# One semaphore for the eight row gathers of a batch in a one-core graph network kernel

## The chip, the cores and the metric

The kernel runs on one core of one Trainium2 chip. The metric is the device time of one execution in microseconds; the time of a kernel is the median of its runs. Engines are named as in the profile: PE (TensorE), PEld (its weight loads), DVE (VectorE), ACT (ScalarE), POOL (GpSimd), SP (the engine that issues most loads and stores).

## What is computed

A graph of 12,500 nodes with 128 features and 212,500 edges, sorted by target node (`dst`), goes through four layers, each followed by a residual sum and a layer norm. The reference, cut to what matters:

```python
# 1 attention over the edges of each target, 8 heads of 16
h = x @ W_in + b_in;  q, k, v = h @ Wq + bq, h @ Wk + bk, h @ Wv + bv
attn = softmax over the edges of one target of sum_d(q[dst] * k[src])
x = layernorm(x + segment_sum(attn * v[src], dst))
# 2 weighted sum
scale = edge_attr_8.sum(1) * edge_attr_64.sum(1)
x = layernorm(x + segment_sum(x[src] * scale, dst))
# 3 maximum of differences
max_diff = segment_max(x[dst] - x[src], dst)
x = layernorm(x + relu(concat(x, max_diff) @ W + b))
# 4 two graph convolutions with degree norm, relu between them
x = layernorm(x + conv(relu(conv(x, W1, b1)), W2, b2))
```

## The kernel before

The edges are cut into 1664 tiles of 128 and these into 208 batches of eight. Five passes run one after the other over all 208 batches: attention (`attention`), the weighted sum (`sum_layer` with `w_` names), the maximum (`min_layer`, `m_` names) and the two convolutions (`sum_layer`, `c_` names). In each pass POOL fetches, for each tile, the 128 rows that `src` names from a table in HBM with one indirect DMA (`gather_rows`, L364): 8320 gathers in all, 1664 a pass. The rows land in a ring of 32 slots, four batches deep. Before a batch POOL waits for the indices (`idx_loaded`) and for the consumer to be done with the batch four before (`released`, L360). Each of the 32 slots has its own semaphore `gathered[slot]`, which a landed gather raises by 16.

The consumers wait slot by slot:

- in the attention DVE multiplies keys and queries (`prod`, L467) in two halves of four tiles, after four waits for each half (L465). The rest of a DVE step is two reductions (L484), the copy of `total` (L497), the one-hot matrix of targets (`mark_targets`, L352), the products with v (L520), a forward and a backward scan of 8 x 1024 (L529, L538) and small updates (L546 to L567). PE follows with transposes and the products L607, then L624, for which L497 waits;
- in the weighted sum ACT scales each tile (L1074) when its slot has landed, and PE multiplies it with the one-hot matrix (L1098);
- in the convolutions PE multiplies the gathered tile itself (L1098), one wait and one product of two matmul passes a tile;
- in the maximum PE transposes each tile (L1191), four into a bank, and DVE scans each bank (L1170).

In the sum passes a DVE step is: in the weighted one two sums of edge attributes and a product (L1041, L1042, L1045), then the one-hot matrix L352 of this batch, which waits for the products of the batch two before, then the eight additions of the batch before into `acc` (L1060), four from each of two banks. Since DVE works in program order, the L352 that follows the additions of a batch starts when these are done. In the maximum a step is: additions (L1158), two scans (L1170), L352. One step in four also carries parts of a `PairStage`, which turns 256 finished nodes and normalises them. After the last batch of a pass the last pair stages run, and the next pass starts behind a barrier, since it gathers from the table that this one wrote.

Of the kernel before, what the change touches and what calls it, by code (L numbers as in the profile page):

```python
# [34 lines left out]
RING = 32  # L35
# [15 lines left out]
def wait(engine, sem, value):  # L51

    if not isinstance(value, int) or value > 0:
        engine.wait_ge(sem, value)  # L54
# [21 lines left out]
class Memory:  # L76


    def __init__(self, nc, ctx):
        self.nc, self.ctx = nc, ctx  # L80
        self.acc = self.sb("acc", [P, NP])
        self.den = self.sb("den", [HEADS + 1, NP])
        self.rel = self.sb("rel", [P, TILES], BF)
        self.rel_end = self.sb("rel_end", [P, TILES], BF)
        self.base = self.sb("base", [1, TILES], I32)
        self.tight = self.sb("tight", [1, BATCHES], I32)
        self.regular = self.sb("regular", [1, 1], I32)
        self.iota = self.sb("iota", [P, P])
        self.ident = self.sb("ident", [P, P])
        self.ones = self.sb("ones", [P, P])  # L90

        self.count, self.mask, self.dinv = (self.sb(name, [P, NP // P]) for name in ("count", "mask", "dinv"))
        self.expand = self.sb("expand", [HEADS, P])
        self.idx = self.sb("idx", [P, RING], I32)
        self.bank = [ctx.enter_context(nc.psum_tensor(f"bank{i}", [P, 512], FP)) for i in range(8)]
        self.gathered = [self.sem(f"gathered{i}") for i in range(RING)]
        self.idx_loaded = [self.sem(f"idx_loaded{i}") for i in range(4)]
        self.q_dram = nc.dram_tensor("q_rows", [NP, D], FP, kind="Internal").ap()
        self.kv_dram = nc.dram_tensor("kv_rows", [NP, 2 * D], FP, kind="Internal").ap()
        self.rows_dram = [nc.dram_tensor(f"rows{i}", [PAIRS * PAIR if i else NP, D], FP, kind="Internal").ap() for i in range(5)]  # L100
        self.start_neg = nc.dram_tensor("start_neg", [1, TILES * P], BF, kind="Internal").ap()
        self.end_neg = nc.dram_tensor("end_neg", [1, TILES * P], BF, kind="Internal").ap()
        self.start_pos = nc.dram_tensor("start_pos", [1, TILES * P], BF, kind="Internal").ap()
        self.gather_steps = self.sem("gather_steps")
        self.gather_rounds = 0
# [249 lines left out]
def gather_rows(nc, mem, pool, table, ring, steps, released, released_per_step, rounds):  # L355


    def gather(s, i, m, on):
        pool.wait_ge(mem.idx_loaded[m], 16 * (rounds + i + 1))
        wait(pool, released, released_per_step * (s - 3))  # L360
        pool.sem_inc(mem.gather_steps, 1)  # L361
        for k in range(8):
            slot = 8 * m + k
            pool.indirect_dma_start(ring[:, slot, :], None, table,  # L364
                                    bass.IndirectOffsetOnAxis(ap=mem.idx[:, slot:slot + 1], axis=0)
                                    ).then_inc(mem.gathered[slot], 16)

    pipeline(pool, steps, 0, 4, gather)

# [7 lines left out]
def attention(nc, mem, src_tiles):  # L377
# [10 lines left out]
    rounds = mem.gather_rounds  # L388
    mem.gather_rounds += TILES // RING
    wide = D + HEADS + 1  # L390
    with ExitStack() as ctx:
# [60 lines left out]
        def _(dve):  # L452
# [4 lines left out]
            def batch(s, i, m, on):  # L457
                m1, m2, m3 = (m - 1) % 4, (m - 2) % 4, (m - 3) % 4
                if on(1):
                    for g in range(2):  # L460

                        q, slot = 2 * (s - 1) + g, 8 * m1 + 4 * g
                        dve.wait_ge(qe_ready, q + 1)
                        for k in range(4):
                            dve.wait_ge(mem.gathered[slot + k], 16 * (rounds + i + 1 - int(m < 1)))  # L465
                        wait(dve, score_ready, q - 1)
                        nc.vector.tensor_tensor(prod[:, g, :].rearrange("e (k f) -> e k f", k=4), kv[:, slot:slot + 4, 0:D],  # L467
                                                ps_q[g][:, :].rearrange("e (k f) -> e k f", k=4), ALU.mult).then_inc(prod_ready, 1)
# [518 lines left out]
def sum_layer(nc, mem, name, table, src_tiles, stage, attr64=None, attr8=None):  # L987


    rounds = mem.gather_rounds  # L990
    mem.gather_rounds += TILES // RING
    weighted = attr64 is not None
    with ExitStack() as ctx:  # L993
# [71 lines left out]
        @block.scalar  # L1065
        def _(act):
            def scale(s, i, m, on):
                if on(0) and weighted:
                    act.wait_ge(weight_ready, s + 1)
                    for k in range(8):  # L1070
                        t, slot = 8 * s + k, 8 * m + k
                        act.wait_ge(mem.gathered[slot], 16 * (rounds + i + 1))
                        wait(act, sums_ready, t - 15)
                        nc.scalar.activation(scaled[:, m % 2, k, :], rows[:, slot, :], ACT.Copy,  # L1074
                                             scale=weight[:, m % 2, k:k + 1]).then_inc(scaled_ready, 1)

            pairs.prepare_scalar(act)
            run_pass(nc, mem, act, mybir.EngineType.Activation, 0, scale, pairs.scalar, pairs.last_step)
            pairs.wait_stored(act)

        @block.tensor
        def _(pe):
            def sums(s, i, m, on):
                if not on(0):
                    return
                for k in range(8):
                    t, slot, bank = 8 * s + k, 8 * m + k, m % 2 * 2 + k // 4
                    if k % 4 == 0:
                        wait(pe, added, t - 12)
                    if k == 0:  # L1090
                        pe.wait_ge(onehot_ready, s + 1)
                    if weighted:
                        pe.wait_ge(scaled_ready, t + 1)
                        source = scaled[:, m % 2, k, :]
                    else:
                        pe.wait_ge(mem.gathered[slot], 16 * (rounds + i + 1))
                        source = rows[:, slot, :]
                    nc.tensor.matmul(mem.bank[bank][:, k % 4 * P:(k % 4 + 1) * P], source, onehot[:, m % 2, k, :],  # L1098
                                     start=True, stop=True).then_inc(sums_ready, 1)

            pairs.wait_weights(pe)
            run_pass(nc, mem, pe, mybir.EngineType.PE, 0, sums, pairs.tensor, pairs.last_step, pairs_first=True)


def min_layer(nc, mem, table, src_tiles, stage):
# [5 lines left out]
    with ExitStack() as ctx:  # L1111
# [69 lines left out]
        def _(pe):  # L1181
            def step(s, i, m, on):
                if on(0):

                    for g in range(2):
                        q = 2 * s + g
                        wait(pe, minT_ready, q - 1)
                        for k in range(4):
                            slot = 8 * m + 4 * g + k
                            pe.wait_ge(mem.gathered[slot], 16 * (rounds + i + 1))  # L1190
                            last = nc.tensor.transpose(mem.bank[g][:, k * P:(k + 1) * P], rows[:, slot, :], mem.ident[:, :])  # L1191
                        last.then_inc(rowsT_ps, 1)
                if on(1):
# [253 lines left out]
```

## Time and profile before

| | |
|---|---|
| median of 3 runs | 11835.65 us (11827.82 to 11847.49) |
| the profiled execution's span | 11828.6 us |
| POOL busy | 8706.9 us, 74% of the span |
| PE busy | 7558.6 us, 64% |
| DVE busy | 6694.8 us, 57% |
| ACT busy | 1745.3 us, 15% |

POOL's busy time counts the gathers alone; 0.30 us between two gathers, in which POOL waits for nothing that the profile shows, comes on top. The five passes gather from 152 to 2955 us, 3132 to 5270, 5297 to 7456, 7512 to 9663 and 9690 to 11803. PE's granted clock is given as a share of 2.4 GHz, so 0.50 is the level of 1.2 GHz.

### The profile page before, as it was taken

The page shows a single profiled execution, that of the slowest core. Times are in us where ns is not written, and L with a number is a line of the kernel's source. Part 1 is how long each engine was busy: PE and PEld are TensorE (multiplying, and loading weights), DVE is VectorE, ACT ScalarE, POOL GpSimd, SP SyncE. Part 2 cuts the span into 40 slices and gives each one's busy share as a digit, 9 for nine tenths or more (in the row PEclk, how much of TensorE's full clock was granted, in tenths as well). Part 3 has the DMA queues.
Part 4 walks back from the last instruction along what each step waited for, and adds up shares of the span by engine and source line. Part 5 has one row for each costly group of instructions (what it writes and reads, how often), then busy time and mean ns, then how long its engine had stood idle before and what let it go on. Part 6 is the DMA issues. An engine that isn't in the chain of part 4 may idle for free. (4 is left out here: it accounts for less than half of the span.)

```text
span 11828.6 us, 151308 instructions
## 1 busy us (share of the span) xinstructions
PE 7558.6 (64%) x30901; PEld 5561.3 (47%) x30902; DVE 6694.8 (57%) x14319; ACT 1745.3 (15%) x4100; POOL 8706.9 (74%) x8330
## 2 busy tenths in 40 slices
PE   6666766666466666656666666566666656666665
PEld 4555655555333333335555555444444433444443
DVE  7888888888644444445666666433333333444444
ACT  0111111111333333321111111000000000000000
POOL 4777777777377777767777777677777767777776
PEclk8888888878555555557777777555555555555555
DMA  4333333323333333332333333222222222222222
GB/s 153 86 85 87 85 86 86 86 84 86 103 87 90 91 90 89 90 83 79 88 90 88 89 88 90 55 59 61 61 61 61 60 56 58 65 65 67 65 65 65
DMA packets 797147, 940.91 MB, mean 80 GB/s; under 512 B 341083, under 2 KB 579461, under 8 KB 796806
## 3 DMA queue, kind: packets, MB, share of 16 engines
q0 software_dynamic: 292864, 654.84, 20.8%
q1 hardware_dynamic: 437302, 250.89, 7.7%
q10 hardware_dynamic: 66640, 32.13, 0.9%
q14 instruction: 310, 2.54, 0.1%
q8 instruction: 31, 0.51, 0.0%
HBM read 845.16 MB, written 59.34 MB: 76 GB/s over the span
## 5 line engine op out<-in xcount | busy, mean ns | idle before, releaser
L364 POOL DMA_INDIRECT c_rows<-rows,idx x3328 | 3248.6, 976 | 1098.7 <-issue 956.6
L1098 PE MATMUL bank<-c_onehot,c_rows 128*128 128x128 f32 x6656 | 2610.5, 497 | 1587.8 <-DMA c_rows<-rows,idx 1428.7
L1060 DVE TENSOR_TENSOR acc<-acc,bank 128x128 f32 x4992 | 1442.6, 289 | 3682.2 <-PE bank L1098 3176.6
L1098 PEld LDWEIGHTS bank<-c_onehot,c_rows 128*128 128x128 f32 x6656 | 1664.3, 311 | 2541.5 <-DMA c_rows<-rows,idx 1952.5
L364 POOL DMA_INDIRECT kv<-kv_rows,idx x1664 | 2164.9, 1301 | 777.0 <-issue 492.6
L364 POOL DMA_INDIRECT w_rows<-rows,idx x1664 | 1630.7, 980 | 684.5 <-issue 505.9
L364 POOL DMA_INDIRECT m_rows<-rows,idx x1664 | 1650.6, 992 | 534.9 <-issue 474.8
L1098 PE MATMUL bank<-w_onehot,w_scaled 128*128 128x128 f32 x3328 | 1301.6, 500 | 837.0 <-ACT w_scaled L1074 793.7
L1098 PEld LDWEIGHTS bank<-w_onehot,w_scaled 128*128 128x128 f32 x3328 | 831.7, 311 | 1311.2 <-ACT w_scaled L1074 1259.6
L1191 PE MATMUL bank<-ident,m_rows 128*128 128x128 f32 x1664 | 470.5, 328 | 741.0 <-DMA m_rows<-rows,idx 737.8
L1074 ACT ACTIVATE w_scaled<-w_rows,w_weight 128x128 f32<-128x128 f32 x1664 | 666.7, 401 | 1437.5 <-DMA w_rows<-rows,idx 1021.3
L1170 DVE TENSOR_TENSOR_SCAN minT<-m_resets,minT,bank 128x512 f32<-128x512 bf16 x415 | 531.2, 1280 | 392.2 <-PE bank L1191 375.0
L607 PE MATMUL bank<-pv,onehot 128*128 128x137 f32 x3328 | 675.7, 381 | 120.0 <-DVE den L563 112.2
L1158 DVE TENSOR_TENSOR acc<-acc,bank 128x128 f32 x1664 | 480.7, 289 | 368.5 <-PE bank L1210 137.1
L607 PEld LDWEIGHTS bank<-pv,onehot 128*128 128x128 f32 x3328 | 619.3, 274 | 137.6 <-issue 137.6
L1191 PEld LDWEIGHTS bank<-ident,m_rows 128*128 128x128 f32 x1664 | 233.2, 148 | 950.0 <-DMA m_rows<-rows,idx 807.3
L1210 PE MATMUL bank<-lasts,mins 128*128 128x128 f32 x3328 | 627.6, 368 | 2.9 <-DVE acc L1158 2.7
L1210 PEld LDWEIGHTS bank<-lasts,mins 128*128 128x128 f32 x3328 | 624.2, 288 | 3.6 <-issue 3.6
L352 DVE TENSOR_TENSOR c_onehot<-iota,rel 128x1024 f32<-128x1024 f32 x416 | 510.9, 1229 | 23.6 <-issue 18.4
L529 DVE TENSOR_TENSOR_SCAN scan<-resets,carry,scan 8x1024 f32<-8x1024 bf16 x208 | 485.2, 2333 | 4.2 <-ACT scan L683 3.3
L653 PE MATMUL bank<-q_win,onehotT 128*128 128x128 f32 x3328 | 471.4, 301 | 14.9 <-DMA q_win<-q_rows 1.3
L538 DVE TENSOR_TENSOR_SCAN scan<-resets,scan 8x1024 f32<-8x1024 bf16 x208 | 473.9, 2278 | 7.1
(174 smaller groups left out, 7574.4 us busy)
## 6 DMA issues: line engine op xcount, KB each, us to landing
w_a<-in_attr SPq DMA_DIRECT2D x208, 256.0 KB
m_resets<-start_pos SPq DMA_DIRECT2D x208, 256.0 KB
c_rows<-rows,idx POOLq DMA_INDIRECT x3328, 2.5
kv<-kv_rows,idx POOLq DMA_INDIRECT x1664, 3.0
w_rows<-rows,idx POOLq DMA_INDIRECT x1664, 2.5
m_rows<-rows,idx POOLq DMA_INDIRECT x1664, 2.5
idx<-in_src_tiles SPq DMA_DIRECT2D x1040, 4.0 KB
q_win<-q_rows SPq DMA_DIRECT2D x208, 64.0 KB
```

Source lines behind the costliest of these rows:

```text
L352: return nc.vector.tensor_tensor(out, nodes, targets, ALU.is_equal)
L364: pool.indirect_dma_start(ring[:, slot, :], None, table, bass.IndirectOffsetOnAxis(ap=mem.idx[:, slot:slot + 1], axis=0)).then_inc(mem.gat ...
L529: nc.vector.tensor_tensor_scan(scan[:, :], resets[:, par, 0, :], scan[:, :], carry[:, 1 - par:2 - par], ALU.add, ALU.max).then_inc(forward ...
L538: nc.vector.tensor_tensor_scan(scan[:, ::-1], resets[:, par, 1, ::-1], scan[:, ::-1], -BIG, ALU.add, ALU.max).then_inc(backward_done, 1)
L607: last = nc.tensor.matmul(ps_total[:, 0:wide], onehot[:, 8 * m + k, :], pv[:, m % 2, k, :], start=(k == 0), stop=(k == 7))
L1060: nc.vector.tensor_tensor(window, window, mem.bank[bank][:, k % 4 * P:(k % 4 + 1) * P], ALU.add).then_inc(added, 1)
L1074: nc.scalar.activation(scaled[:, m % 2, k, :], rows[:, slot, :], ACT.Copy, scale=weight[:, m % 2, k:k + 1]).then_inc(scaled_ready, 1)
L1098: nc.tensor.matmul(mem.bank[bank][:, k % 4 * P:(k % 4 + 1) * P], source, onehot[:, m % 2, k, :], start=True, stop=True).then_inc(sums_read ...
L1158: nc.vector.tensor_tensor(window, window, mem.bank[4 + k // 4][:, k % 4 * P:(k % 4 + 1) * P], ALU.add).then_inc(added, 1)
L1170: nc.vector.tensor_tensor_scan(minT[:, slot, :], resets[:, m % 2, g * 512:g * 512 + 512], mem.bank[g][:, :], start, ALU.add, ALU.min).then ...
L1191: last = nc.tensor.transpose(mem.bank[g][:, k * P:(k + 1) * P], rows[:, slot, :], mem.ident[:, :])
L1210: last = nc.tensor.matmul(mem.bank[4 + g][:, k * P:(k + 1) * P], mins[:, slot, k * D:(k + 1) * D], lasts[:, m % 2, 4 * g + k, :], start=Tr ...
```

## The change

`gathered` becomes a list of four semaphores, one for each batch position m in the ring. The eight gathers of a batch raise the same one, by 16 each, 128 in all. A consumer waits once, before its first tile of the batch, for the full 128. No instruction that computes or moves data is added, taken away or put elsewhere, on any engine; POOL's and SP's programs stay as they are, with another semaphore number in the gathers. DVE waits before the first half of `prod` and no more before the second; ACT, and PE in three passes, wait before the first tile of eight.

```diff
-        self.gathered = [self.sem(f"gathered{i}") for i in range(RING)]
+        self.gathered = [self.sem(f"gathered{i}") for i in range(RING // 8)]
...
-                                    ).then_inc(mem.gathered[slot], 16)
+                                    ).then_inc(mem.gathered[m], 16)
...
                         dve.wait_ge(qe_ready, q + 1)
-                        for k in range(4):
-                            dve.wait_ge(mem.gathered[slot + k], 16 * (rounds + i + 1 - int(m < 1)))
+                        if g == 0:
+                            dve.wait_ge(mem.gathered[m1], 128 * (rounds + i + 1 - int(m < 1)))
...
                     act.wait_ge(weight_ready, s + 1)
+                    act.wait_ge(mem.gathered[m], 128 * (rounds + i + 1))
                     for k in range(8):
                         t, slot = 8 * s + k, 8 * m + k
-                        act.wait_ge(mem.gathered[slot], 16 * (rounds + i + 1))
...
-                        pe.wait_ge(mem.gathered[slot], 16 * (rounds + i + 1))
+                        if k == 0:
+                            pe.wait_ge(mem.gathered[m], 128 * (rounds + i + 1))
...
                         wait(pe, minT_ready, q - 1)
+                        if g == 0:
+                            pe.wait_ge(mem.gathered[m], 128 * (rounds + i + 1))
                         for k in range(4):
                             slot = 8 * m + 4 * g + k
-                            pe.wait_ge(mem.gathered[slot], 16 * (rounds + i + 1))
```

## Rows read from the trace of the kernel before

**Rows 1.** Windows, one per pass: length, PE, PEld, DVE, ACT, POOL busy, clock.

```profile
152.00:2955.00 2803.00, 1922.51 (x12348) 1638.38 (x12348) 2395.49 (x3489) 541.80 (x1237) 2164.91 (x1664) 0.82 0.31 86
3132.00:5270.00 2138.00, 1318.38 (x3414) 844.90 (x3414) 987.51 (x2816) 709.44 (x1799) 1630.73 (x1664) 0.50 0.33 89
5297.00:7456.00 2159.00, 1425.46 (x7320) 1212.13 (x7320) 1389.38 (x2814) 325.87 (x640) 1650.62 (x1664) 0.77 0.33 87
7512.00:9663.00 2151.00, 1370.36 (x3691) 897.48 (x3692) 801.96 (x2054) 36.29 (x92) 1643.06 (x1664) 0.50 0.23 60
9690.00:11803.00 2113.00, 1324.43 (x3415) 845.44 (x3416) 852.92 (x2330) 53.99 (x138) 1605.59 (x1664) 0.50 0.24 64
```

**Rows 2.** POOL's waits: us in total, times, longest us.

```profile
POOL kv L364 <- DVE pv L520: 144.8, 47, 4.1
...
POOL c_rows L364 <- PE bank L1098: 57.0, 187, 0.3
```

**Rows 3.** The tile kv on POOL: nanoseconds shortest, median, longest; who waited.

```profile
L364 POOL DMA_INDIRECT kv<-kv_rows,idx x1664: 942/946/2762, 152.2 to 2953.6; - x185
...
  DVE prod L467: 19.1, 6
```

**Rows 4.** Timeline, first convolution, POOL, PE and DVE: start, length, instruction, idle before.

```profile
8503.35 0.94 POOL L364 DMA_INDIRECT c_rows<-rows,idx  x1 [0.30 <-issue]
...
8505.93 0.79 PE L1098 MATMUL bank<-c_onehot,c_rows 128*128 128x128 f32 x2 [0.47 <-DMA c_rows<-rows,idx]
...
8506.86 1.54 DVE L1060 TENSOR_TENSOR acc<-acc,bank 128x128 f32 x4 [3.97 <-PE bank L1098]
...
8508.32 1.28 DVE L352 TENSOR_TENSOR c_onehot<-iota,rel 128x1024 f32<-128x1024 f32 x1
8508.34 0.94 POOL L364 DMA_INDIRECT c_rows<-rows,idx  x1 [0.30 <-issue]
```

**Rows 5.** Timeline, weighted sum, POOL and DVE.

```profile
4308.46 0.95 POOL L364 DMA_INDIRECT w_rows<-rows,idx  x1 [0.31 <-issue]
...
4309.03 1.23 DVE L352 TENSOR_TENSOR w_onehot<-iota,rel 128x1024 f32<-128x1024 f32 x1
...
4309.71 1.36 POOL L364 DMA_INDIRECT w_rows<-rows,idx  x1 [0.30 <-issue]
```

**Rows 6.** Timeline, maximum, POOL and DVE.

```profile
6409.65 1.28 DVE L1170 TENSOR_TENSOR_SCAN minT<-m_resets,minT,bank 128x512 f32<-128x512 bf16 x1 [2.44 <-PE bank L1191]
6410.29 0.94 POOL L364 DMA_INDIRECT m_rows<-rows,idx  x1 [0.30 <-issue]
...
6410.85 1.20 DVE L352 TENSOR_TENSOR lasts<-iota,rel_end 128x1024 f32<-128x1024 f32 x1
...
6411.54 1.33 POOL L364 DMA_INDIRECT m_rows<-rows,idx  x1 [0.31 <-issue]
```

**Rows 7.** Timeline, second convolution, POOL and DVE.

```profile
10614.74 0.94 POOL L364 DMA_INDIRECT c_rows<-rows,idx  x1 [0.30 <-issue]
...
10615.09 1.23 DVE L352 TENSOR_TENSOR c_onehot<-iota,rel 128x1024 f32<-128x1024 f32 x1
...
10615.99 1.15 POOL L364 DMA_INDIRECT c_rows<-rows,idx  x1 [0.31 <-issue]
```

**Rows 8.** Timeline, attention, PE: two groups of eight products in two passes each.

```profile
1456.96 4.01 PE L607 MATMUL bank<-pv,onehot 128*128 128x137 f32 x16 [0.55 <-DVE den L563]
1471.01 2.14 PE L607 MATMUL bank<-pv,onehot 128*128 128x137 f32 x16 [0.56 <-DVE den L563]
```

**Rows 9.** Waits of all engines, two of DVE's; then prod on the timeline.

```profile
DVE prod L467 <- issue: 203.2, 205, 3.8
...
DVE total L497 <- PE bank L624: 111.4, 124, 4.6
```

```profile
1523.88 1.29 DVE L467 TENSOR_TENSOR prod<-kv,bank 128x512 f32<-128x512 f32 x2 [0.17 <-issue]
```

**Rows 10.** Timeline, end of the second convolution, PE: the last tile's product.

```profile
11806.33 0.79 PE L1098 MATMUL bank<-c_onehot,c_rows 128*128 128x128 f32 x2 [0.95 <-DMA c_rows<-rows,idx]
```

## The prediction, made before the changed kernel was run

> **What bounds the kernel now.** I read the engines' busy shares first (POOL leads with 74%), then the windows of the five passes [rows 1], then what POOL waits for [rows 2], then the timeline of each pass. The reader is to see three things.
>
> POOL's gathers set the pace of the four passes behind the attention. A gather takes 0.942 us at the least [rows 3] and 0.30 us lie between two, so one starts every 1.25 us: four of them lie between 8503.35 and 8508.34 [rows 4]. A pass of 1664 gathers cannot take less than 1664 x 1.25 = 2070 us, and the four passes take 2113 to 2159 us [rows 1]. In the convolutions the wait on PE is 57.0 us in 187 pieces of 0.3 us at most [rows 2], which is only the usual gap under another name. The consumers follow: PE's product of a tile starts when the tile has landed and is over before the next lands.
>
> What a pass takes beyond 2070 us is gathers that run longer than 0.942 us. From POOL's busy time [rows 1] less 1664 x 0.942 = 1567.5 us I get 63 us for the weighted sum, 83 for the maximum, 76 and 38 for the convolutions: 260 us in all, or per batch (208 a pass) 0.30, 0.40, 0.36 and 0.18 us, 0.31 in the mean. The timelines show when they come. A gather is long when the one-hot comparison L352 on DVE is running as it starts. L352 began 0.57 us after the start of a gather and the next gather took 1.36 us, 0.42 too long [rows 5]; 0.56 us after, and 0.39 too long [rows 6]; 0.35 us after, and 0.21 too long [rows 7]. So the loss is the offset of L352 within POOL's period of 1.25 us, less 0.15. But where L352 began 0.02 us ahead of a gather, that gather took 0.94 us, and so lost nothing [rows 4]. The cost is a sawtooth: zero just after a gather starts, rising to about 1.1 us just before the next one, then zero again.
>
> The attention is different. DVE waited for gathered rows 6 times in the whole pass, 19.1 us [rows 3], all near its start, while POOL waited for DVE 144.8 us in 47 waits [rows 2]. A batch takes 2803 / 208 = 13.5 us, of which DVE is busy 11.5 [rows 1]. DVE is the bound there, with its gaps.
>
> **The change part by part.** *Fewer waits.* POOL's program is the same, so nothing is gained on the bound of the last four passes; on PE and ACT the waits removed are not on it. In the attention DVE loses six of eight waits a batch, plus one that moves, and DVE is the bound. What they cost now shows as 0.17 us of idle ahead of `prod` [rows 9], which the profile puts to nothing else. Of the 203.2 us in this group most belongs to one step in four, up to 3.8 us each; I take these as the jump back of the loop, which stays. In 124 of 208 batches DVE waits further on, at L497, for PE's L624, 0.9 us each [rows 9]; PE gets there from the end of the step before, not from `prod`, and so an earlier `prod` only makes that wait longer. That leaves 84 batches x 0.17 = 14 us gained. Bounds: 0 if all is absorbed, and 208 x 0.34 = 71 us if twice the gap is won everywhere (the second half of `prod` has waits too, hidden beside the first half's 0.65 us).
>
> *A later first tile.* In the attention the rows have landed before DVE asks in all but 6 batches, so it is nothing there but some 0.6 us a batch at the start. In the other passes the consumer now sleeps until the eighth gather lands and then does eight tiles in a row. Queued behind this wait on PE are the batch's products and the pair stages' transposes of the next step; on ACT the scalings; and DVE's additions wait for PE. POOL does not feel it: it waits for the batch four before, and by then three batches of 8 x 1.25 = 10 us have gone by, against some 4 us that the work is later. It is felt at the end of a pass, where no gather covers it. Eight products take 4.01 us at the low clock level and 2.14 at the high one [rows 8], so 0.50 or 0.27 us each (of 137 columns, where L1098 has 128, so a little too much). Seven of them now lie behind the last landing, where one lay before [rows 10]. The sum passes run at 0.50 of the clock [rows 1], 1.2 GHz: 7 x 0.50 = 3.5 us, three times. In the maximum the first scan of 1.28 us [rows 6] and a few transposes come behind the landing: 1.7 us. Together **12 us**, between 7 (high level) and 14.
>
> *A moved L352.* This is the term that decides. In a convolution now: the eighth gather of a batch starts at 8503.35, its product at 8505.93, the additions end and L352 starts at 8508.32 [rows 4]. That is 4.97 us, four periods almost exactly, hence the offset of next to nothing. After the change the last product is seven products later, 1.9 us at the high clock level and 3.5 at the low one; in periods of 1.25 that is a shift of 0.65 or of 1.0 us. PE's bursts may lift the clock as those of the attention and the maximum do (0.82 and 0.77 [rows 1]), so both, and mixtures within a burst, are open. Applied to my four samples: the offset of 0 [rows 4] becomes 0.6 or 1.0, a loss of 0.5 or 0.8; 0.35 [rows 7] becomes 1.0 or 0.1, a loss of 0.85 or 0; 0.57 [rows 5] becomes 1.2 or 0.3, 1.05 or 0.15. In the maximum the shift is a scan of 1.28 us and three transposes (0.13 to 0.25 us each by the passes of [rows 8]), 1.7 to 2.0 us, or 0.4 to 0.75 beyond a period: 0.56 [rows 6] becomes 0.96 to 1.3, a loss between 0.8 and 1.1, or none once past 1.23. The mean over the samples is 0.5 to 0.8, and it can't be had closer, since 0.1 us of error moves an offset across the edge. I take the mean of the sawtooth over all offsets, (1.25 - 0.15)^2 / (2 x 1.25) = 0.48 us a batch. Against 0.31 now, over 4 x 208 = 832 batches: **+143 us**. Bounds: no loss at all, -260 us; 0.85 in the mean, +445.
>
> A rule bears on this. The Trainium skill, "SBUF — State Buffer", section "Who interferes with whom", says that DVE with two inputs in SBUF and a reading GpSimd instruction share a port pair, that the first to issue holds it for its whole run and that the other fully blocks. The trace agrees on who disturbs whom, but not to the letter: the gather issued 0.02 us into an L352 was not held [rows 4]. By the letter each gather started within L352 would last to its end, the loss would be the offset less 0.03, 0.60 in the mean, and this term would be (0.60 - 0.31) x 832 = +240 us.
>
> *The sum.* 11828.6 - 14 + 12 + 143 = 11969.6 us for a profiled execution. The median of the runs stands 7 us above the profiled span: **11977 us**, 1.2% slower.
>
> **The rivals.** *Forecast, spread offsets:* mean loss of 0.34 to 0.60 a batch, 11860 to 12075 us. For it: four passes, four kinds of step in each (only one in four has a pair stage part, one has the loop's jump) and a clock that may change within a burst scatter the offsets.
>
> *Locked at the bad side:* a pass repeats itself, so its steps can sit at offsets of 0.8 to 1.2 throughout. At a mean loss of 0.60 to 0.90 it gives 12075 to 12325 us. For it: three of my samples can land there; against: not all at one clock level.
>
> *Locked at the good side, faster:* the place is L352 in the four passes, the same sawtooth; from a mean loss below 0.28 the kernel is faster. At 0.15 it gains 0.16 x 832 = 133 us: 11700 us. For it: the edge is sharp, and two samples fall just beyond it at the low level. Against: the second convolution is at 0.18 already and has little left to win.
>
> *No change:* the waits are all hidden and the mean of the losses stays at 0.28 to 0.34: 11835 us, the tail and the attention cancelling. This is also what one gets if offsets did not matter, and the long gathers came from something else that does not move.
>
> *POOL comes to wait for the consumers.* At most if PE were 30 us late, which nothing shows; it has no price here.
>
> **How the numbers follow.** Forecast 0.50, bad side 0.20, good side 0.20, no change 0.10. The range of 8 in 10 takes the forecast whole, half of the bad side and half of the good side: 11785 to 12130 us; the likeliest case alone has 11860 to 12075. Faster by over 0.2% (24 us, about what a measurement can tell) 0.20, within it 0.10, slower 0.70.
>
> **What would show it.** POOL's busy time per pass, from which the loss a batch follows as above: I expect the second convolution to rise most, from 1606 us toward 1670. L352 should stand at other offsets, and a gather that starts 0.02 to 1.2 us into it should still be short or long by the same rule. The attention should shrink by 0 to 30 us, with POOL's waits for DVE smaller by as much, and PE should show eight products in one piece a batch in the sum passes. The prediction is wrong if POOL's busy time in the last four passes stays near 6530 us in sum, if POOL starts to wait for PE or ACT, or if the ends of the passes grow by more than 4 us each. The term I trust least is the offset of L352, to which everything else is small.

## The result and the profile after

The changed kernel takes 11932.35 us (median of 4 runs, 11921.14 to 11938.58) against 11833.45 us for the kernel before beside it (4 runs, 11827.82 to 11847.49): a ratio of 1.0077, 95% interval 1.0062 to 1.0091. It is **0.8% slower**. The profiled execution of after has a span of 11936.9 us, 108.3 more than the 11828.6 of before. The forecast was 11977 us.

The windows of the five passes of after, in the columns of [rows 1]: length, PE, PEld, DVE, ACT and POOL busy, PE's granted clock, DMA share and GB/s:

```profile
151.00:2942.00 2791.00, 1946.47 (x12339) 1665.21 (x12338) 2389.41 (x3489) 541.73 (x1236) 2162.02 (x1664) 0.81 0.31 87
3117.00:5245.00 2128.00, 786.25 (x3404) 727.81 (x3404) 988.16 (x2812) 550.06 (x1794) 1620.17 (x1664) 0.59 0.34 89
5274.00:7416.00 2142.00, 1215.91 (x7314) 1162.93 (x7314) 1379.76 (x2809) 323.99 (x640) 1634.84 (x1664) 0.79 0.33 88
7475.00:9671.00 2196.00, 835.63 (x3680) 777.72 (x3680) 798.11 (x2050) 36.28 (x92) 1688.15 (x1664) 0.60 0.22 58
9701.00:11908.00 2207.00, 786.76 (x3404) 730.90 (x3404) 852.48 (x2326) 53.98 (x138) 1699.02 (x1664) 0.58 0.24 61
```

Read beside [rows 1], line by line, this says where the 108 us came from. The attention is 12 us shorter, the weighted sum 10 and the maximum 17. The first convolution is 45 us longer and the second 94. In each of the last four passes POOL's busy time moved by as much as the pass: -10.6, -15.8, +45.1 and +93.4 us, together from 6530.0 to 6642.2. POOL's program has the same 1664 gathers in each, so the gathers themselves ran longer. Behind each of these four passes lies a stretch without gathers, up to the next pass or to the end; the four grew by 11 us in sum. The gathers that start while L352 runs take 248 us beyond 0.942 us each in before and 355 in after (added up gather by gather from the two traces), so 107 of the 112 us stand there.

What must be seen on the way is that PE's busy time in the second convolution fell from 1324 to 787 us, and its granted clock rose from 0.50 to 0.58, while the pass became 94 us longer. PE was not the bound, and its work in one piece is no gain.

The waits of after (us in total, times, longest us) answer to [rows 2] and [rows 9]:

```profile
DVE prod L467 <- issue: 169.0, 51, 6.4
...
POOL kv L364 <- DVE pv L520: 135.6, 58, 4.0
DVE total L497 <- PE bank L624: 119.8, 133, 4.6
...
POOL c_rows L364 <- PE bank L1099: 89.0, 292, 0.3
...
DVE onehot L352 <- issue: 16.2, 44, 0.4
```

DVE's small idle times ahead of `prod` went from 205 to 51, and 34 us of idle time went with them; the 51 that stay, one step in four, are the long ones of 3.3 us in the mean. Of the 34 us 8 came back at L497 and 16 as short idle times ahead of the attention's L352, a group that before doesn't have. POOL waits 9 us less for DVE. In the convolutions POOL's wait for PE is still the ordinary gap of 0.3 us.

The timeline of the first convolution of after, POOL, PE and DVE (start, length, instruction, idle time before it), in a stretch like that of [rows 4]:

```profile
8525.81 0.94 POOL L364 DMA_INDIRECT c_rows<-rows,idx  x1 [0.31 <-issue]
...
8526.34 0.41 DVE L856 TENSOR_TENSOR first_conv_y<-bank,dinv 128x256 f32<-128x256 f32 x1
...
8526.90 1.23 DVE L352 TENSOR_TENSOR c_onehot<-iota,rel 128x1024 f32<-128x1024 f32 x1
...
8527.06 1.89 POOL L364 DMA_INDIRECT c_rows<-rows,idx  x1 [0.30 <-issue]
...
8531.94 3.75 PE L1099 MATMUL bank<-c_onehot,c_rows 128*128 128x128 f32 x16 [6.40 <-DMA c_rows<-rows,idx]
...
8534.12 1.55 DVE L1060 TENSOR_TENSOR acc<-acc,bank 128x128 f32 x4 [6.00 <-PE bank L1099]
...
8535.87 1.55 DVE L1060 TENSOR_TENSOR acc<-acc,bank 128x128 f32 x4 [0.20 <-PE bank L1099]
...
8536.74 0.95 POOL L364 DMA_INDIRECT c_rows<-rows,idx  x1 [0.30 <-issue]
...
8537.33 1.22 DVE L352 TENSOR_TENSOR c_onehot<-iota,rel 128x1024 f32<-128x1024 f32 x1
...
8537.99 1.38 POOL L364 DMA_INDIRECT c_rows<-rows,idx  x1 [0.30 <-issue]
```

The whole chain is in these rows. PE waits 6.40 us for the landing of the batch's last tile and then does eight products in one piece. DVE's second group of additions starts when the last of these is over, and L352 starts behind that group (the group ends at 8535.87 + 1.55 = 8537.42; an instruction of DVE starts some 0.08 us before the recorded end of the one ahead of it, here as in the other rows). It lands 0.59 us behind the start of a gather, and the next gather takes 1.38 us, 0.44 too long. One batch earlier, where a piece of the pair stage (L856) stands between, it lands 1.09 us behind, and the gather takes 1.89, 0.95 too long. Both are the offset less 0.15, the sawtooth of the prediction.

### The profile page after: what moved, and what is told of

The parts are those of the page before. It is cut to its first block and busy times, and to the rows that moved or that the text cites. A ratio compares the mean times of both kernels' runs of the same rounds, so it can differ in the third digit from the quotient of the medians.

```text
span 11936.9 us, 149890 instructions
## 1 busy us (share of the span) xinstructions
PE 5769.6 (48%) x30901; PEld 5192.2 (43%) x30902; DVE 6680.7 (56%) x14319; ACT 1585.7 (13%) x4100; POOL 8816.2 (74%) x8330
## 5 line engine op out<-in xcount | busy, mean ns | idle before, releaser
L364 POOL DMA_INDIRECT c_rows<-rows,idx x3328 | 3387.2, 1018 | 1104.5 <-issue 924.6
L1099 PE MATMUL bank<-c_onehot,c_rows 128*128 128x128 f32 x6656 | 1547.1, 427 | 2801.4 <-DMA c_rows<-rows,idx 2775.8
L1099 PEld LDWEIGHTS bank<-c_onehot,c_rows 128*128 128x128 f32 x6656 | 1442.1, 329 | 2915.7 <-issue 2192.5
L364 POOL DMA_INDIRECT w_rows<-rows,idx x1664 | 1620.2, 974 | 682.3 <-issue 506.6
L1099 PE MATMUL bank<-w_onehot,w_scaled 128*128 128x128 f32 x3328 | 774.4, 427 | 1360.0 <-ACT w_scaled L1074 1332.6
L1099 PEld LDWEIGHTS bank<-w_onehot,w_scaled 128*128 128x128 f32 x3328 | 719.0, 328 | 1418.5 <-ACT w_scaled L1074 1313.4
L1193 PE MATMUL bank<-ident,m_rows 128*128 128x128 f32 x1664 | 380.7, 405 | 861.2 <-DMA m_rows<-rows,idx 861.2
L1074 ACT ACTIVATE w_scaled<-w_rows,w_weight 128x128 f32<-128x128 f32 x1664 | 508.6, 388 | 1586.9 <-DMA w_rows<-rows,idx 1510.0
L1193 PEld LDWEIGHTS bank<-ident,m_rows 128*128 128x128 f32 x1664 | 304.7, 211 | 901.2 <-issue 703.1
L352 DVE TENSOR_TENSOR c_onehot<-iota,rel 128x1024 f32<-128x1024 f32 x416 | 508.0, 1222 | 24.5 <-issue 18.2
L653 PEld LDWEIGHTS bank<-q_win,onehotT 128*128 128x128 f32 x3328 | 452.5, 218 | 59.7 <-ACT onehotT L689 54.6
L1212 PE MATMUL bank<-lasts,mins 128*128 128x128 f32 x3328 | 468.8, 302 | 3.4 <-DVE acc L1159 3.4
```

What stands on the lines that cost most here:

```text
L352: return nc.vector.tensor_tensor(out, nodes, targets, ALU.is_equal)
L364: pool.indirect_dma_start(ring[:, slot, :], None, table, bass.IndirectOffsetOnAxis(ap=mem.idx[:, slot:slot + 1], axis=0)).then_inc(mem.gat ...
L653: last = nc.tensor.matmul(ps_q[g][:, k * D:(k + 1) * D], onehotT[:, g, k * P:(k + 1) * P], q_win[:, m % 2, 0 if shared else 4 * g + k, :], ...
```

## The experiments

**1. Is it the shared semaphore, or the moment of the wait?** The kernel before with its 32 slot semaphores and its attention, where only the consumers of the last four passes wait for all eight slots ahead of their first tile (ACT's scalings, PE's products, and PE's transposes in the maximum, which are not shown):

```diff
                     for k in range(8):
+                        act.wait_ge(mem.gathered[8 * m + k], 16 * (rounds + i + 1))
+                    for k in range(8):
...
-                        act.wait_ge(mem.gathered[slot], 16 * (rounds + i + 1))
...
-                        pe.wait_ge(mem.gathered[slot], 16 * (rounds + i + 1))
+                        for j in range(8 if k == 0 else 0):
+                            pe.wait_ge(mem.gathered[8 * m + j], 16 * (rounds + i + 1))
```

> Keeps the 32 slot semaphores and the attention of before, but in the other four passes the consumer waits for all eight slots of a batch ahead of its first tile. Theory (it is the moment of the wait that moves L352 against POOL's gathers): POOL busy as in after, near 1620 us in the weighted sum, 1635 in the maximum and 3387 in the two convolutions together; the attention keeps its 2802 us, so about 12 us more than after, 11945 us, ratio 1.009. Rival (gathers that raise one shared semaphore are slower or land later): as before, ratio 1.000, 3249 us in the convolutions.

Measured: 11986.11 us (11976.8 to 11990.79), ratio 1.0127 (1.0111 to 1.0142). Its windows for the attention, the first and the second convolution:

```profile
152.00:2966.00 2814.00, 1926.88 (x12358) 1635.57 (x12356) 2398.97 (x3491) 543.41 (x1238) 2172.53 (x1664) 0.82 0.31 86
...
7502.00:9705.00 2203.00, 832.46 (x3680) 776.45 (x3680) 797.96 (x2050) 36.31 (x92) 1695.67 (x1664) 0.60 0.23 58
9737.00:11953.00 2216.00, 783.25 (x3404) 729.69 (x3404) 850.69 (x2326) 53.99 (x138) 1709.21 (x1664) 0.58 0.24 61
```

The slowdown of the convolutions is there in full (POOL busy 1696 and 1709 us, where after has 1688 and 1699) without a single shared semaphore. So it is the later first tile that does it. The kernel is even 0.5% slower than after, where 0.1% was expected. In the profiled executions 46 us lie between the two: 22 in the attention, whose code is that of before and which takes 10 us more here than there, and 26 in longer gathers of the weighted sum and the convolutions (POOL busy +8, +8 and +10). The gaps between gathers are the same, so it isn't the waits as such; L352 sits at somewhat worse offsets, and what puts it there no run tells.

**2. What does the attention's part bring alone?** The batch semaphores and the one wait in the attention, and everything else as before:

```diff
-                        for k in range(4):
-                            dve.wait_ge(mem.gathered[slot + k], 16 * (rounds + i + 1 - int(m < 1)))
+                        if g == 0:
+                            dve.wait_ge(mem.batch_gathered[m1], 128 * (rounds + i + 1 - int(m < 1)))
```

> One semaphore a batch and one wait in the attention alone; the other four passes are those of before with slot semaphores. Theory (six of eight waits gone from DVE, which bounds this pass, partly absorbed at L497): the attention 10 to 14 us shorter, from 2802 to about 2790 us between its first and last gather, the rest unchanged, ratio 0.999. Rival (the shorter attention of after was chance between executions): 1.000, pass at 2802 us. A gain of 71 us, the upper bound of the prediction, would be 0.994.

Measured: 11828.39 us (11809.92 to 11847.63), ratio 0.9996 (0.9987 to 1.0005). Against no change the whole kernel can't tell it. The window of the attention:

```profile
152.00:2948.00 2796.00, 1938.15 (x12350) 1656.44 (x12349) 2390.37 (x3489) 542.93 (x1238) 2165.95 (x1664) 0.81 0.31 86
```

The pass alone shows more. From the first gather's start to the last one's end the kernels of this study with before's attention took 2802, 2813, 2811 and 2807 us (before, experiments 1, 4 and 6), those with the new one 2791, 2795, 2797, 2792, 2784 and 2805 (after, experiments 2, 3, 5, 7 and 8): 14 us less in the mean, with one of the six inside the other group. It is a gain of about the forecast size, a tenth of a per cent. This run also shows how far a pass can move by itself: the first convolution, whose code here is that of before, takes 2128 us where before takes 2150, all of it in the length of its gathers. So a difference of some 20 us in one convolution of one profile proves nothing; the +45 and +93 stand clear of it.

**3 and 4. Is it L352's access to SBUF that holds the gathers?** The row of node numbers that L352 compares with is copied once per pass into a PSUM bank that is free in the sum passes, and L352 reads it there. Then only one of its inputs lies in SBUF. Experiment 3 does so in after, experiment 4 in before; the maximum is left as it was.

```diff
+            nc.vector.tensor_copy(mem.bank[4][:, 0:P], mem.iota[:, :]).then_inc(iota_ready, 1)
+            dve.wait_ge(iota_ready, 1)
...
-                    mark_targets(nc, mem, mem.rel, onehot[:, m % 2, :, :], s).then_inc(onehot_ready, 1)
+                    mark_targets(nc, mem, mem.rel, onehot[:, m % 2, :, :], s, mem.bank[4][:, 0:P]).then_inc(onehot_ready, 1)
```

> After, with the row of node numbers that L352 reads copied once a pass to PSUM bank 4 in the three sum passes, so that L352 has one input in SBUF and one in PSUM; its place and length stay. Theory (L352 stretches gathers because both inputs lie in SBUF, and only so): no long gathers beside it, POOL busy falls to 1664 x 0.943 = 1570 us in each of the three passes, from 1620 and 3387 to 1570 and 3140, 300 us less: 11635 us, ratio 0.983, and the slowdown of the change is gone. Rival (a gather is long at such offsets whatever DVE reads): POOL busy stays at 1620 and 3387, ratio 1.008.

> Before, with the same copy to PSUM in the three sum passes. Theory: POOL busy falls by 63 + 76 + 38 = 177 us, 11658 us, ratio 0.985; beside the same edit on after, which gains 300 us, the two kernels then differ by less than 0.3%, the after version ahead by some 15 us (attention and maximum), which leaves the offset of L352 as the whole of the slowdown. Rival (offset does not matter, or only in part): the two still differ by 0.8%, or no gain in either.

Measured: 11649.12 us for experiment 3 (11645.92 to 11665.07), ratio 0.9842 (0.9827 to 0.9857), and 11670.23 us for experiment 4 (11659.99 to 11678.4), ratio 0.9858 (0.9843 to 0.9873). Windows of experiment 3 from the weighted sum to the second convolution:

```profile
3126.00:5205.00 2079.00, 790.01 (x3404) 730.32 (x3404) 987.94 (x2813) 550.05 (x1794) 1570.82 (x1664) 0.59 0.35 91
5234.00:7378.00 2144.00, 1234.26 (x7314) 1182.65 (x7314) 1381.18 (x2808) 323.68 (x640) 1636.03 (x1664) 0.78 0.34 88
7436.00:9519.00 2083.00, 834.32 (x3680) 776.48 (x3680) 797.84 (x2051) 36.28 (x92) 1575.35 (x1664) 0.60 0.24 62
9550.00:11634.00 2084.00, 784.31 (x3404) 729.52 (x3404) 851.94 (x2327) 53.97 (x138) 1576.32 (x1664) 0.59 0.26 65
```

and the maximum and the second convolution of experiment 4:

```profile
5242.00:7406.00 2164.00, 1425.46 (x7319) 1211.28 (x7319) 1387.77 (x2812) 325.90 (x640) 1656.64 (x1664) 0.77 0.34 87
...
9571.00:11651.00 2080.00, 1324.15 (x3415) 845.45 (x3416) 852.17 (x2331) 53.96 (x138) 1572.23 (x1664) 0.50 0.25 65
```

POOL's busy time in the three sum passes is now 1570 to 1576 us in both kernels, against the least possible of 1567.5. The maximum, which was not touched, stays at 1636. With that the loss of after in the convolutions is gone in full: 2196 and 2207 us became 2083 and 2084, 3 to 4 us above experiment 4's 2080. And DVE's busy time in them is that of after to 1 us. So no work, no wait and no semaphore made the difference, only what L352 reads and when. The two kernels now differ by 21 us the other way in their medians (13 in the profiled executions), with intervals that overlap. This isn't the merit of the new waits alone: in the profiles the attention gives 14 us, and 21 come from the maximum, where L352 still reads SBUF twice and sits at better offsets than in experiment 4 (POOL busy 1636 against 1657); against them stand 13 us of longer ends and starts between the passes and 7 in the convolutions. Without the maximum the new waits are no better than the old ones.

A timeline of experiment 3, second convolution, POOL and DVE:

```profile
10609.83 0.42 DVE L887 TENSOR_TENSOR second_conv_r<-second_conv_r,dinv 128x256 f32<-128x256 f32 x1 [0.16 <-DVE second_conv_r L885]
10609.94 1.13 POOL L364 DMA_INDIRECT c_rows<-rows,idx  x1 [0.30 <-issue]
...
10611.38 0.94 POOL L364 DMA_INDIRECT c_rows<-rows,idx  x1 [0.31 <-issue]
...
10612.06 1.22 DVE L352 TENSOR_TENSOR c_onehot<-bank,rel 128x1024 f32<-128x1024 f32 x1
10612.63 0.94 POOL L364 DMA_INDIRECT c_rows<-rows,idx  x1 [0.30 <-issue]
```

L352 starts 0.68 us behind a gather, an offset that would have cost 0.53 us, and the next gather takes 0.94. The little that is left comes from other instructions of the same kind: L887 has both inputs in SBUF, runs when a gather starts, and that gather takes 1.13 us. In the whole of experiments 3, 4, 7 and 8 2424 gathers start while a L352 with an input in PSUM runs, and none of them takes more than 0.96 us.

The Trainium skill ("SBUF — State Buffer", section "Who interferes with whom") says that a DVE instruction with at most one input in SBUF, outside the modes that use two ports, doesn't contend with GpSimd, and that one with two such inputs contends with a GpSimd instruction that reads SBUF. These two kernels agree, with POOL's 1570 us in the weighted sum against 1620 in after.

**5, 6 and 7. Is it the offset, and not the amount of work?** A reduction of 640 constants on DVE (0.81 us) is put ahead of L352 in the two convolutions. It reads one SBUF input, nothing reads its result, and all it does is to delay L352. Experiment 5 puts it in after, experiment 6 in before, experiment 7 in experiment 3, where offsets should not matter.

```diff
+                    if not weighted:
+                        nc.vector.tensor_reduce(idle[:, m:m + 1], mem.ones[:, :].unsqueeze(1).to_broadcast([P, 5, P])[:, :, 0:128], AX.XY, ALU.add)
                     mark_targets(nc, mem, mem.rel, onehot[:, m % 2, :, :], s).then_inc(onehot_ready, 1)
```

> After, with one more DVE instruction ahead of each L352 in the two convolutions: a reduction of 640 constants into a column that nothing reads, about 0.8 us, so L352 starts some 0.75 us later. Theory (sawtooth): in after L352 stands 0.56 to 1.12 us behind the start of a gather; 0.75 us later most of it stands just behind the start of the next one, at 0.1 to 0.6. The loss of the convolutions falls from 0.6 to about 0.15 us a batch: POOL busy there from 3387 to about 3200 us, 190 us less, 11740 us, ratio 0.992, although DVE has 340 us more to do. Rival (DVE being later or busier is itself what costs): slower than after, 1.008 or more.

> Before, with the same instruction of 0.8 us ahead of each L352 in the two convolutions. Theory: here L352 stands at offsets near 0 to 0.5, and 0.75 us later at 0.7 to 1.2, the bad side. The loss goes from 0.36 and 0.18 us a batch to some 0.55 and 0.8: POOL busy in the convolutions from 3249 to about 3430 us, 180 us more, ratio 1.015. So one edit makes one kernel faster and the other slower. Rival (a delay of this kind is hidden beside the gathers): 1.000.

> The kernel that reads the node numbers from PSUM (e3_after_iota_psum), with the same instruction of 0.8 us ahead of L352 in the convolutions. Theory: where L352 holds no gather its offset doesn't matter, so no change against that kernel: POOL busy in the convolutions 3152 us, ratio to before 0.984. Rival (the delay acts by another way than the offset, or its reduction holds gathers itself): POOL busy moves by 50 us or more.

Measured: 11792.8 us for experiment 5 (11778.88 to 11798.11), ratio 0.9953 (0.9936 to 0.9969); 12011.05 us for experiment 6 (12006.19 to 12016.66), ratio 1.0141 (1.0125 to 1.0158); 11643.18 us for experiment 7 (11633.67 to 11649.52), ratio 0.9831 (0.9815 to 0.9848). The gathers of the two convolutions among POOL's groups (busy us, mean ns of one; then idle us before them and what ended it), first after:

```profile
L364 POOL DMA_INDIRECT c_rows<-rows,idx x3328 | 3387.2, 1018 | 1104.5 <-issue 924.6 <-DMA idx<-in_src_tiles 90.9 <-PE bank L1099 89.0
```

then experiment 5 (after with the delay):

```profile
L364 POOL DMA_INDIRECT c_rows<-rows,idx x3328 | 3238.2, 973 | 1104.4 <-issue 923.2 <-DMA idx<-in_src_tiles 91.0 <-PE bank L1102 90.2
```

experiment 6 (before with the delay; without it 3248.7 by [rows 1]):

```profile
L364 POOL DMA_INDIRECT c_rows<-rows,idx x3328 | 3422.7, 1028 | 1098.8 <-issue 969.9 <-DMA idx<-in_src_tiles 85.3 <-PE bank L1101 43.6
```

and experiment 7 (experiment 3 with the delay; without it 1575.35 + 1576.32 = 3151.7):

```profile
L364 POOL DMA_INDIRECT c_rows<-rows,idx x3328 | 3148.8, 946 | 1104.3 <-issue 924.0 <-DMA idx<-in_src_tiles 90.7 <-PE bank L1105 89.6
```

The same useless instruction takes 149 us off after, puts 174 us on before, and is worth nothing where L352 reads PSUM. The idle time before the gathers is 1099 to 1105 us in all of these kernels: nobody waits longer or shorter, the gathers themselves change. Experiments 6 and 7 came out as expected. In experiment 5 the sign did, but not the size: 149 us of POOL's time for the 190 expected, since the loss fell to 0.21 and 0.29 us a batch and not to 0.15 (POOL busy 1610 and 1628 us). The timelines show how. In experiment 5, second convolution, POOL and DVE:

```profile
10622.20 0.94 POOL L364 DMA_INDIRECT c_rows<-rows,idx  x1 [0.30 <-issue]
...
10622.90 0.81 DVE L1051 TENSOR_REDUCE c_idle<-ones 128x1 f32<-128x640 f32 x1
...
10623.45 0.95 POOL L364 DMA_INDIRECT c_rows<-rows,idx  x1 [0.30 <-issue]
10623.63 1.21 DVE L352 TENSOR_TENSOR c_onehot<-iota,rel 128x1024 f32<-128x1024 f32 x1
...
10624.70 0.96 POOL L364 DMA_INDIRECT c_rows<-rows,idx  x1 [0.30 <-issue]
```

Here L352 was pushed across the edge: without the reduction it would have begun 0.70 us behind a gather, at a loss of 0.55; it began 0.18 us behind the next one, and the loss is 0.02. In experiment 6, same pass and engines:

```profile
10633.44 0.94 POOL L364 DMA_INDIRECT c_rows<-rows,idx  x1 [0.30 <-issue]
...
10633.65 0.81 DVE L1051 TENSOR_REDUCE c_idle<-ones 128x1 f32<-128x640 f32 x1
...
10634.38 1.22 DVE L352 TENSOR_TENSOR c_onehot<-iota,rel 128x1024 f32<-128x1024 f32 x1
10634.69 1.73 POOL L364 DMA_INDIRECT c_rows<-rows,idx  x1 [0.30 <-issue]
```

Here an offset of 0.21, nearly free, became 0.94 with a loss of 0.79.

This is the test that the rivals don't survive. More waits, a later release of buffers, a dearer DVE or a slower PE would each make the kernel with the added instruction equal or slower, never 1.2% faster. The control of experiment 7 shows that the instruction does it through L352's offset and by no other way.

**8. Does the same hold in the maximum?** Experiment 3 with a reduction of 1024 constants (1.20 us) ahead of L352 in the maximum, where L352 still reads SBUF twice.

> The same kernel (e3_after_iota_psum) without that delay in the convolutions, but with a reduction of 1024 constants, 1.1 us, ahead of L352 in the maximum, where all PSUM banks are in use and L352 still reads both inputs from SBUF. Its offsets of 0.3 to 0.7 move by 1.0 us, past the start of the next gather, to 0.1 to 0.45. Theory: POOL busy in the maximum from 1636 to about 1590 us, ratio to before 0.980. Rival (other instructions with two SBUF inputs, such as those of the pair stage, carry the loss of this pass): it stays at 1636 us, 0.984; or DVE becomes late there and POOL's gathers are held more, 1650 us or above.

Measured: 11655.01 us (11647.37 to 11664.08), ratio 0.9837 (0.9821 to 0.9854): a **miss**. The maximum:

```profile
5239.00:7378.00 2139.00, 1216.08 (x7314) 1159.01 (x7314) 1609.69 (x3012) 327.25 (x640) 1631.35 (x1664) 0.81 0.33 88
```

POOL's busy time is 1631 us where I expected 1590, and 1636 without the delay. The rival in the expectation, other DVE instructions that carry the loss of this pass, is not the reason: gathers that start while L352 runs hold 61 of the 64 us. Two batches of its timeline, POOL and DVE, show that the offsets didn't move together:

```profile
6401.02 0.94 POOL L364 DMA_INDIRECT m_rows<-rows,idx  x1 [0.30 <-issue]
6401.56 1.22 DVE L352 TENSOR_TENSOR lasts<-iota,rel_end 128x1024 f32<-128x1024 f32 x1
6402.27 1.32 POOL L364 DMA_INDIRECT m_rows<-rows,idx  x1 [0.30 <-issue]
...
6411.38 0.94 POOL L364 DMA_INDIRECT m_rows<-rows,idx  x1 [0.30 <-issue]
6411.59 1.22 DVE L352 TENSOR_TENSOR lasts<-iota,rel_end 128x1024 f32<-128x1024 f32 x1
6412.63 1.00 POOL L364 DMA_INDIRECT m_rows<-rows,idx  x1 [0.30 <-issue]
```

The sawtooth itself holds for both (0.54 gives a loss of 0.38, 0.21 gives 0.06). The premise of the expectation was wrong: it took offsets of 0.3 to 0.7, but in the trace of experiment 3 48 of the 206 L352 of this pass stand outside 0.2 to 0.8, and L352 starts 1.11 us behind the start of the reduction, which is near a whole period of 1.25. So the delay brought more of them just behind a gather (71 below 0.2 us where there were 23), but others onto the dear side (23 at 0.8 to 1.0 us where there was one), and the mean loss hardly moved. DVE is 75% busy in this pass with the delay and also has the scans and the pair stages to do; what sets L352's start in each step is left open.

## Why the prediction was right, and where its sizes were off

**What bounds the kernel.** Right. In every kernel of this study each of the four passes behind the attention lasts POOL's busy time plus 507 us of gaps (weighted sum of after: 2127.0 us from the first gather's start to the last one's end, less 1620.2), whatever PE and DVE do. One product was wrong on the way: 1664 x 1.25 is 2080, not 2070. With the mean gap of 0.305 us in these traces the least time of a pass is 1567.5 + 507 = 2074 us. The losses were taken from POOL's busy time and don't hang on it.

**The sawtooth, and L352 as the cause.** Right, and shown: it holds at the offsets of after (0.59, 1.09) and at those made on purpose (0.18, 0.94), and it goes away with L352's second SBUF input. It holds for whole traces too. In the ten kernels 4355 gathers of these four passes start 0.04 us or more into a L352 with both inputs in SBUF and have over 0.2 us of it left; each of them takes 0.942 us and what is left of L352, less 0.11 to 0.13.

**The sign.** Right, by the likeliest case, and for its reason: most of it stands in the second convolution, which sat at the good offset (0.18 us a batch by the sum of the prediction) and went to (1699.0 - 1567.5) / 208 = 0.63. The four passes have 0.25, 0.32, 0.58 and 0.63, 0.45 in the mean, where the prediction took 0.48 from the mean of the sawtooth, and 0.31 before.

**The size of this term.** 112 us for 143. That the mean of the sawtooth over all offsets came so close (0.48 for 0.45) is partly luck. The offsets aren't spread evenly: in the first convolution of after 139 of 208 lie between 0.4 and 0.8 us, and in the weighted sum half lie below 0.2. The mean is two passes that got worse and two that got better. Two steps below it were mis-sized:
- *The product.* I took 0.50 us at the low level from products of 137 columns [rows 8], so 3.5 us or a shift of 1.0 us beyond whole periods, and 0.65 at the high level. By the rows of after a burst of eight takes 3.75 us, 0.47 each, and the last product of before took 0.79 alone [rows 10]. The end moves by 3.75 - 0.79 = 2.96 us, two periods and 0.46 us. The clock stood at 0.58 to 0.60 of full speed in these passes, between the levels, but nearer the low one. With 0.46 the samples would have told the convolutions better: 0 [rows 4] gives 0.46 and 0.35 [rows 7] gives 0.81, a loss of 0.3 to 0.65, where I had 0.5 to 0.85 or none. In the second convolution the median offset of all 208 L352 went from 0.25 to 0.69, a shift of 0.44.
- *The weighted sum and the maximum.* I gave all four passes the same loss. In the weighted sum the losses went down (0.30 to 0.25), in the maximum too (0.40 to 0.32), 26 us in sum; the median offsets went from 0.36 to 0.16 and from 0.58 to 0.42. Their chains from the landing to L352 are longer (ACT's scalings and three small operations of DVE in the one, the scans in the other), and the held gathers move the offset themselves: the weighted sum of experiment 3, which is that of after without held gathers, has a median of 0.53. Why these two passes came out on the good side, no run tells. A sample from the weighted sum of after, POOL and DVE, lies just behind the edge:

```profile
4302.64 0.94 POOL L364 DMA_INDIRECT w_rows<-rows,idx  x1 [0.30 <-issue]
4302.72 1.22 DVE L352 TENSOR_TENSOR w_onehot<-iota,rel 128x1024 f32<-128x1024 f32 x1
4303.89 0.94 POOL L364 DMA_INDIRECT w_rows<-rows,idx  x1 [0.30 <-issue]
```

**The letter of the rule.** The prediction priced the Trainium skill's rule ("SBUF — State Buffer", "Who interferes with whom") at +240 us if a gather always lasts to the end of the L352 that it starts in. Measured were 112. What is left of L352 is overstated by it by some 0.12 us a held gather, and the gather 0.02 us into a L352 was free [rows 4]. The price also set a mean by the letter (0.60) against losses of before as measured (0.31), so this excess, 0.12 x 832 = 100 us, came in on one side only.

**The attention.** -11.6 us for -14, from the first gather's start to the last one's end, and 14 us in the mean over ten kernels. The gaps ahead of `prod` close as predicted, 34 us by the waits' rows. The absorption was mis-sized: at L497 I had it at 124 x 0.17 = 21 us, and 8 were measured there; another 16, which I hadn't foreseen, stand ahead of the attention's L352. That the remainder met the forecast of 14 is luck in part. The prediction also counts the waits wrongly: by the diff DVE has eight waits a batch before and one after, so seven are gone, not six.

**The ends of the passes.** +11.1 us for +12 (2.1, 2.3, 3.6 and 3.1 behind the four passes). The last product of after, with its end behind the last gather:

```profile
11906.78 0.94 POOL L364 DMA_INDIRECT c_rows<-rows,idx  x1 [0.30 <-issue]
...
11911.26 3.76 PE L1099 MATMUL bank<-c_onehot,c_rows 128*128 128x128 f32 x16 [8.19 <-DMA c_rows<-rows,idx]
```

3.76 us lie behind the last landing, where 0.79 did [rows 10]; that is 3.0 us for the 3.5 of the sum.

**The sum.** Predicted +141 on the profiled span, measured +108.3: -11.6 (attention), +112.2 (gathers), +11.1 (ends), and -3.4 before and between the first passes. The median came out 45 us below the forecast and inside the likeliest case's own range.

**The rivals.** "Locked at the bad side" was half seen: the two convolutions did settle at 0.58 and 0.63, but not above 0.60 in the mean of four. "POOL comes to wait for the consumers" did not occur: POOL's waits for PE in the convolutions are pieces of 0.3 us at most, as before. Experiment 1 shows that the later wait without the shared semaphore gives the same loss.

**The changed kernel as a version.** Neither of the two is best: experiment 7, the new waits with L352's node numbers in PSUM, takes 11643.18 us (1.7% less than before), and experiment 3, which is the same without the useless reduction, 11649.12; their intervals overlap, so experiment 3 is the one to keep. Most of this gain is L352's input in PSUM: experiment 4, with the old waits, takes 11670.23 us.

## What to carry to other kernels

When a periodic stream on POOL is the bound and DVE works beside it in batches, first ask which DVE instructions read SBUF twice, and give one of their inputs a home in PSUM if a bank is free: it took 1.4% off before and 2.3% off after here, and took away in three of five passes what hid the waits' own worth. Until that is done, an edit of the waits is worth what it does to the offset between the two engines, modulo POOL's period, and its own merit can vanish in that. An idle instruction ahead of the suspect, in both kernels, shows within a few runs whether a difference is an offset. Its length should be far from a whole period, and the offsets of the whole pass should be read first, not those of one batch: experiment 8 lacked both.

## What the runs showed of the hardware

- A gather is held by what is left of the DVE instruction when it starts, less about 0.12 us. In the first convolution of after L352 ran until 8528.13 and the gather from 8527.06 lost 0.95 of these 1.07 us; in experiment 3 L887 ran until 10610.25 and the gather from 10609.94 lost 0.19 of 0.31. It is the same rule for two instructions, of 1.23 and of 0.42 us, and over all L352 that read SBUF twice (4355 gathers, ten traces) the 0.12 lies between 0.11 and 0.13.
- The order within a few hundredths decides all: 0.02 us into L352 a gather is free [rows 4], 0.16 us into it (8526.90 to 8527.06) it loses 0.95 us. Over the ten traces 6 of the 136 gathers that start less than 0.02 us into L352 are held, 28 of the 86 at 0.02 to 0.04, and all from 0.04 on. L352 begun 0.08 us behind the start of a gather costs neither this gather nor, but for hundredths, the next.
- When the gather is the free one, DVE pays, but little: L352 took 1.28 us there [rows 4] and 1.20 to 1.23 in the other rows shown. Over the ten traces it is 1.26 to 1.29 us beside the 188 free gathers that start within 0.04 us of it, and 1.21 in the mean beside the later ones. So the cost is a whole gather's delay of up to 1.1 us on POOL or some 0.06 us on DVE, by who is first.
- Eight products in one piece are 3.75 us, one alone 0.79. PE's busy time in a sum pass falls by 40% by that, with nothing gained, since PE isn't the bound.
